# Lists of an expert's tokens made one expert at a time, beside the matmuls of the expert two places ahead

## The diff under test

The lists are made per expert. `ge`, `tile1`, `lo`, `found`, `idxf` and `kept` shrink to one expert's size, and `parts` becomes two buffers in turn. The seven comparisons with constants become one comparison with a row of bounds. The one-hot lanes of an expert are made in two halves. The 42 matmuls of a list (`find`) now write columns beside the output columns of a bank of `pd` rather than `pt`. Ahead of the first matmul of expert 0 only its own list is made; that of expert 1 is found between the two halves of expert 0's matmuls up; those of experts 2 to 7 are found in the second half of the matmuls down of the expert two places ahead, and VectorE prepares their one-hots between its weighings, one expert earlier. TensorE's wait on `s_fin` falls away. VectorE waits for the end of the gathers of experts 0 and 1 before it makes the lanes of the next expert.

```diff
-        parts = sb("parts", [SP_P, E8 * SP_C, 5, JT], bf16)
+        parts = [sb(f"parts{s}", [SP_P, SP_C, 5, JT], bf16) for s in range(2)]
...
@@ block.tensor
-            for e in range(E8):
-
-                pe.wait_ge(s_hl, e + 1)
-                for c in range(SP_C):
-                    last = V.matmul(pt[0:ROWT, 0 if e < 2 else 1, e * 5 * JT:(e + 1) * 5 * JT], hotlo[e % 2][:, c, :],
-                                    parts[:, e * SP_C + c, :, :].rearrange("p a b -> p (a b)"),
-                                    start=c == 0, stop=c == SP_C - 1)
-                last.then_inc(s_fd, 1)
-            pe.wait_ge(s_fin, 1)
+            def find(s, n):
+
+                pe.wait_ge(s_hl, n)
+                for c in range(SP_C):
+                    last = V.matmul(pd[0:ROWT, RT - 1 - s, C:C + 5 * JT], hotlo[s][:, c, :],
+                                    parts[s][:, c, :, :].rearrange("p a b -> p (a b)"), start=c == 0, stop=c == SP_C - 1)
+                last.then_inc(s_fd, 1)
...
-            def down(s, g, it, first):
+            def down(s, g, it, first, listed=None):
...
                 for j in range(RT):
                     if not (first and g == 0):
                         pe.wait_ge(s_oo, m0 + (g * RT + j - RT + 1))
+                    if listed is not None and j == RT - 1 - s:
+                        find(s, listed)
...
                 up(s, 0, it, first)
+                if first:
+                    find(1, 2)
                 pe.wait_ge(s_yt, n + 1)
                 up(s, 1, it, False)
+                if first:
+                    pe.wait_ge(s_ci, 2)
                 down(s, 0, it, first)
                 if more:
                     transposes(1 - s, None, it * 4 + (2 * s + 2), (it + s) * (16 * JT) + 16 * JT)
-                down(s, 1, it, False)
+                down(s, 1, it, False, it * 2 + (s + 3) if listed else None)
+            find(0, 1)
             transposes(0, 0, None, 16 * JT)
...
@@ block.vector
-            for j in range(JT + 1):
-                last = V.tensor_scalar(ge[:, :, j], flat(rank[:]), float(ROWT * j), None, ALU.is_ge)
-            po.then(last)
...
+            for j in range(JT + 1):
+                last = V.memset(bounds[:, j:j + 1], float(ROWT * j))
             po.then(last)
...
+            def split(s, e, ch):
+
+                wait(dve, s_hl, e)
+                wait(dve, s_fd, e + (-1))
+                r = one(rank, e)
+                ch.then(V.tensor_tensor(ge[:], r.unsqueeze(2).broadcast_to([SP_P, SP_C, JT + 1]),
+                                        bounds[:].unsqueeze(1).broadcast_to([SP_P, SP_C, JT + 1]), ALU.is_ge))
+                ch.mark(V.tensor_tensor(tile1[:], ge[:, :, 0:JT], ge[:, :, 1:JT + 1], ALU.subtract))
+                ch.then(V.tensor_reduce(lo[:], ge[:, :, 1:JT], AX.X, ALU.add))
+                ch.then(V.scalar_tensor_tensor(lo[:], lo[:], -float(ROWT), r, ALU.mult, ALU.add))
+
+            def spread(s, e):
+                V.tensor_scalar(parts[s][:, :, 0, :], tile1[:], tokp[:, 0:1], None, ALU.mult)
+                V.tensor_tensor(parts[s][:, :, 1, :], tile1[:], per_tile(tokc[:]), ALU.mult)
+                for n in range(3):
+                    V.tensor_tensor(parts[s][:, :, 2 + n, :], tile1[:], per_tile(one(sp3[:, n], e)), ALU.mult)
+
+            def lanes(s, h):
+                n, part = SP_C // 2, slice(h * (SP_C // 2), (h + 1) * (SP_C // 2))
+                last = V.tensor_tensor(hotlo[s][:, part, :], lo[:, part].unsqueeze(2).broadcast_to([SP_P, n, ROWT]),
+                                       lane[:].unsqueeze(1).broadcast_to([SP_P, n, ROWT]), ALU.is_equal)
+                if h == 1:
+                    last.then_inc(s_hl, 1)
+
+            def take_found(s, e, ch):
+                wait(dve, s_ci, e)
+                ch.then(V.tensor_copy(found[:].rearrange("p a j -> p (a j)"), pd[0:ROWT, RT - 1 - s, C:C + 5 * JT]))
+
+            def make_list(s, ch, scattered):
+                ch.mark(V.scalar_tensor_tensor(idxf[:], found[:, 0, :], float(SP_C), found[:, 1, :], ALU.mult, ALU.add))
+                ch.then(V.tensor_tensor(kept[:], found[:, 2, :], found[:, 3, :], ALU.add))
+                if scattered is not None:
+                    dve.wait_ge(s_sc, scattered)
+                V.tensor_copy(cidx[s][:], idxf[:])
+                V.tensor_tensor(ckept[s][:], kept[:], found[:, 4, :], ALU.add).then_inc(s_ci, 1)
...
+            def prepare(s, e):
+                split(s, e, ch)
+                spread(s, e)
+                for h in range(2):
+                    lanes(s, h)
+
+            prepare(0, 0)
+            split(1, 1, ch)
+            spread(1, 1)
+            dve.wait_ge(s_fd, 1)
+            take_found(0, 0, ch)
+            make_list(0, ch, None)
+            dve.wait_ge(s_g[0], 16 * JT)
+            for h in range(2):
+                lanes(1, h)
+            dve.wait_ge(s_fd, 2)
+            take_found(1, 1, ch)
+            make_list(1, ch, None)
+            dve.wait_ge(s_g[1], 16 * JT)
+            prepare(0, 2)
+
+            def expert(s, it, ch, listed, ahead):
+
+                e = it * 2 + s
+                dve.wait_ge(s_ci, e + 1)
                 for j in range(JT):
-                    dve.wait_ge(s_dn, m0 + (j + 1))
-                    V.tensor_scalar(oo[s][:, j, :], pd[0:ROWT, j % RT, 0:C], ckept[s][:, j:j + 1], None, ALU.mult).then_inc(s_oo, 1)
...
+                    dve.wait_ge(s_dn, it * (2 * JT) + (s * JT + j + 1))
+                    if listed and j == JT - 1 - s:
+                        take_found(s, e + 2, ch)
+                    weigh(s, it, j)
+                    if ahead and j == 0:
+                        split(1 - s, e + 3, ch)
+                    if ahead and j == 1:
+                        spread(1 - s, e + 3)
+                    if ahead and 2 <= j < 4:
+                        lanes(1 - s, j - 2)
+                if listed:
+                    make_list(s, ch, (e + 1) * (16 * JT))
...
```

More of the change, by code:

```diff
@@ L1041, in phase_experts @@
         ones, tri = sb("ones", [SP_P, SP_P]), sb("tri", [SP_P, SP_P])
-        ge = sb("ge", [SP_P, E8 * SP_C, JT + 1])
-        tile1 = sb("tile1", [SP_P, E8 * SP_C, JT])
-        parts = sb("parts", [SP_P, E8 * SP_C, 5, JT], bf16)
+        ge = sb("ge", [SP_P, SP_C, JT + 1])
+        tile1 = sb("tile1", [SP_P, SP_C, JT])
+        bounds = sb("bounds", [SP_P, JT + 1])
+        parts = [sb(f"parts{s}", [SP_P, SP_C, 5, JT], bf16) for s in range(2)]
         sp3 = sb("sp3", [SP_P, 3, E8, SP_C], bf16)
@@ L1048, in phase_experts @@
         tokp, tokc = sb("tokp", [SP_P, 1]), sb("tokc", [SP_P, SP_C])
-        lo = sb("lo", [SP_P, E8, SP_C])
+        lo = sb("lo", [SP_P, SP_C])
         lane = sb("lane", [SP_P, ROWT])
         hotlo = [sb(f"hotlo{s}", [SP_P, SP_C, ROWT], bf16) for s in range(2)]
[L1052 to L1055, removed]
+        found = sb("found", [ROWT, 5, JT])
+        idxf = sb("idxf", [ROWT, JT])
+        kept = sb("kept", [ROWT, JT])
         lnv = sb("lnv", [128, 2, CT])
@@ L1077, in phase_experts @@
         s_up, s_hid, s_dn, s_oo, s_sc = sem("up_done"), sem("hidden_ready"), sem("down_done"), sem("out_ready"), sem("scattered")
-        s_cst, s_fin = sem("consts"), sem("lists_ready")
+        s_cst, s_lst = sem("consts"), sem("list_chain")
         block = ctx.enter_context(nc.Block())
@@ L1238, in down, with expert @@
                     last.then_inc(s_dn, 1)
-            def expert(s, it, first, more):
+            def expert(s, it, first, more, listed):
                 pe.wait_ge(s_w[s], it * 48 + 48)
@@ L1249, in expert @@
                     transposes(1 - s, None, it * 4 + (2 * s + 2), (it + s) * (16 * JT) + 16 * JT)
-                down(s, 1, it, False)
+                down(s, 1, it, False, it * 2 + (s + 3) if listed else None)
+            find(0, 1)
             transposes(0, 0, None, 16 * JT)
             for s in range(2):
-                expert(s, 0, s == 0, True)
+                expert(s, 0, s == 0, True, True)
             with pe.Fori(1, E8 // 2 - 1) as it:
                 for s in range(2):
-                    expert(s, it, False, True)
+                    expert(s, it, False, True, True)
             for s in range(2):
-                expert(s, E8 // 2 - 1, False, s == 0)
+                expert(s, E8 // 2 - 1, False, s == 0, False)
         @block.vector
@@ L1329, in _ @@
             po.then(V.tensor_tensor(rank[:], rank[:], flag[:], ALU.add))
-            for j in range(JT + 1):
-                last = V.tensor_scalar(ge[:, :, j], flat(rank[:]), float(ROWT * j), None, ALU.is_ge)
-            po.then(last)
-            po.mark(V.tensor_tensor(tile1[:], ge[:, :, 0:JT], ge[:, :, 1:JT + 1], ALU.subtract))
-            po.then(V.tensor_reduce(flat(lo[:]), ge[:, :, 1:JT], AX.X, ALU.add))
-            po.then(V.scalar_tensor_tensor(lo[:], lo[:], -float(ROWT), rank[:], ALU.mult, ALU.add))
             po.then(V.tensor_copy(sp3[:, 0], score[:]))
@@ L1341, in _ @@
```

(30 more changed lines are left out.)

## What the kernel has to compute

```python
h = concat([tok(x), txt(x_txt)], axis=1)            # 32 x 165 tokens of 256 numbers
h = h + L0_attn(_layernorm(h))                      # RWKV layer
h = h + L0_ffn(_layernorm(h))                       # experts that choose their tokens
h = h + L1_attn(_layernorm(h))                      # delta rule
h = h + L1_ffn(_layernorm(h))                       # top-1 mixture

def L0_ffn(x, gate_w, ln_gamma, ln_beta, fc1s, b1s, fc2s, b2s):
    xf = x.reshape(-1, d)                            # 5280 tokens, d = 256
    k = 5280 // 8                                    # each of 8 experts takes 660 tokens
    scores = (tanh(xf @ gate_w.T) + 1.0) * 0.5
    vals, idx = jax.lax.top_k(scores.T, k)
    y = layernorm(xf[idx.T.reshape(-1)].reshape(k, 8, d), ln_gamma, ln_beta)
    h = gelu(einsum('knd,nfd->knf', y, fc1s) + b1s)  # 256 -> 1024
    o = einsum('knf,ndf->knd', h, fc2s) + b2s        # 1024 -> 256
    o = o * vals.T[:, :, None]
    return xf.at[idx.T.reshape(-1)].add(o.reshape(k * 8, d))
```

## Where the time went without the edit

| what | value |
|---|---|
| time, median of 3 (lowest to highest) | 2623.88 us (2621.22 to 2624.05) |
| profiled execution: its own time | 2616.57 us |
| profiled execution: span on the core | 2614.8 us |
| mean granted TensorE clock | 0.881 |
| busy PE / DVE / ACT / POOL, share of the span | 79% / 64% / 42% / 38% |

### Profiler output for the unedited kernel

The page is one execution under the profiler, slowest core; times in us unless marked ns, Lnnn a source line. Parts: engine busy times, 40 slices in busy tenths (PEclk is TensorE's granted clock), DMA queues, the critical chain, the costliest instruction groups (busy, mean ns, idle before and its releaser), DMA issues.

```text
span 2614.8 us, 27289 instructions
## 1 busy us (share of the span) xinstructions
PE 2070.2 (79%) x8174; PEld 1419.3 (54%) x8174; DVE 1672.7 (64%) x2243; ACT 1095.8 (42%) x2116; POOL 999.8 (38%) x790
## 2 busy tenths in 40 slices
PE   6799999999712899999334688788878887888878
PEld 4566666666402666666212455565556555555656
DVE  2788888888358300000159979778967887788721
ACT  1577787787500122222022343443344334433432
POOL 0000000000000524332247877667756866686620
PEclk7899999999955799999667798898888988999878
DMA  4000000000020023231222222022202221222000
GB/s 136 2 24 12 23 23 14 21 22 17 16 81 0 22 54 96 64 92 24 70 62 59 67 61 67 29 65 58 65 29 63 58 57 32 71 59 64 20 19 9
DMA packets 103608, 119.28 MB, mean 46 GB/s; under 512 B 34903, under 2 KB 93351, under 8 KB 101210
## 3 DMA queue, kind: packets, MB, share of 16 engines
q1 hardware_dynamic: 86534, 101.93, 13.7%
q0 software_dynamic: 11520, 10.85, 2.5%
q10 hardware_dynamic: 5460, 5.41, 0.7%
HBM read 68.60 MB, written 49.52 MB: 45 GB/s over the span
## 4 chain that ended last, share of the span: by engine, by line
PE 28%; ACT 10%; DVE 8%; issue 2%; ACTq 1%; POOL 1%; DMA 1%; SPq 0%; DVEq 0%; POOLq 0%
PE d_py L1842 13%; PE d_pj L1726 6%; ACT d_xw L1994 4%; PE d_py L1726 3%; PE d_pj L1835 2%; PE d_po L1902 2%; DVE d_state L2131 2%; DVE d_pk L2125 1%; DVE d_outer L2128 1%; DVE d_mk L2122 1%; PE d_pj L1724 1%; ACT d_pr L1944 1%; ACTq L2011 1%; ACT d_dd L1922 1%; PE d_py L1724 1%
## 5 line engine op out<-in xcount | busy, mean ns | idle before, releaser
L1659 POOL TENSOR_TENSOR d_mq<-d_state,d_qkvb 128x1024 f32<-128x1024 f32 x165 | 389.3, 2359 | 286.3 <-DVE d_state L2131 279.7
L1842 PE MATMUL d_py<-d_wex,d_xt 128*128 128x256 f32 x1344 | 360.8, 422 | 73.5 <-ACT d_xt L2002 73.5
L1842 PEld LDWEIGHTS d_py<-d_wex,d_xt 128*128 128x128 f32 x1344 | 275.9, 214 | 128.0 <-ACT d_xt L2002 88.8
L1667 POOL TENSOR_TENSOR d_fold<-d_mq 128x512 f32<-128x512 f32 x165 | 227.6, 1379 | 29.4 <-POOL d_mq L1659 18.6
L341 POOL COPY h<-imgs 128x148 f32 (+1 forms) x16 | 6.3, 399 | 603.8 <-DVE xh L907 585.5
L2131 DVE TENSOR_TENSOR d_state<-d_state,d_outer 128x1024 f32<-128x1024 f32 x165 | 225.5, 1367 | 9.7 <-POOL d_mq L1659 4.1
L2125 DVE TENSOR_REDUCE d_pk<-d_mk 128x64 f32<-128x1088 f32 x165 | 213.7, 1295 | 19.7 <-POOL d_mk L1645 6.8
L2122 DVE TENSOR_TENSOR d_mk<-d_state,d_pk 128x1024 f32<-128x1024 f32 x165 | 200.5, 1215 | 13.2 <-issue 9.0
L2128 DVE TENSOR_TENSOR d_outer<-d_u,d_pk 128x1024 f32<-128x1024 f32 x165 | 201.4, 1220 | 5.7
L2002 ACT ACTIVATE d_xt<-d_pj 128x512 f32<-128x512 f32 x168 | 95.1, 590 | 240.8 <-PE d_pj L1835 240.8
L1383 DVE TENSOR_SCALAR e_oo<-e_pd,e_ckept 110x256 f32<-110x256 f32 x48 | 23.2, 484 | 265.9 <-PE e_pd L1236 265.9
(11 more groups left out here) (284 smaller groups left out, 3892.6 us busy)
## 6 DMA issues: line engine op xcount, KB each, us to landing
proj_rows<-d_pr SPq DMA_DIRECT2D x42, 512.0 KB, 2.6
d_qkvb<-proj_rows SPq DMA_DIRECT2D x56, 384.0 KB, 6.9
e_w<-in_w SPq DMA_DIRECT2D x8, 1028.0 KB
e_w<-in_w SPq DMA_DIRECT2D x8, 1024.0 KB
d_h<-acc_rows SPq DMA_DIRECT2D x42, 128.0 KB
o_rows<-d_o SPq DMA_DIRECT2D x56, 96.0 KB, 2.0
d_otm<-o_rows SPq DMA_DIRECT2D x42, 128.0 KB, 2.2
out_dram<-d_outb ACTq DMA_DIRECT2D x41, 128.0 KB
```

Of the source, the lines that this page charges most:

```text
L1659: V.tensor_tensor(heads(mq[t % 2][:]), heads(S[:]), along_i(D[c.par][:, t, 0:HD]), ALU.mult).then_inc(s_mq, 1)
L1667: V.tensor_tensor(out, x[:, :, 0:DH // 2], x[:, :, DH // 2:], ALU.add).then_inc(s_fold, 1)
L1842: last = V.matmul(py[:, 0:C], xt[q % 2][:, n // CT, c, :], wex[:, c, e * C:(e + 1) * C], start=False, stop=q == 3 and n == 2 * CT - 1)
```

## Expected

The prediction took a serial chain before expert 0, then TensorE, to bound the kernel where the change acts. A head 43 us shorter plus 16 us of lists gave -27 us: 2597 us, between 2589 and 2611 us.

## Measured

Change in run time: -1.3%.

The changed kernel takes 2588.29 us (median; 2582.96 to 2592.44) against 2623.97 us for the kernel before (four executions of each): a ratio of 0.9865 with a 95% interval of 0.9852 to 0.9878, that is 35.7 us less. Its profiled execution took 2586.16 us with a span of 2584.4 us, 30.4 us under the span of before.

The account below looks back on a forecast made before the run.

Parts of the forecast that it names:

- The growth of the experts' stage: Once the experts run: seven lists added to TensorE's work, 16 us in all, or 29 us at the slow rate.
- only one expert's lanes and list would lie before the first gather: Head, before expert 0: one expert's preparation instead of eight, putting the first gather at 827.5 us, with ranks ready at 810.7 us.
- the gather would run undisturbed: Head, expert 0: six gathers at 1.39 us take 8.3 us, landing about 2 us; transposes near 838 us, 43 us earlier.
- The rival: Experts' loop: VectorE's preparation starves gathers, about 9 us late for each of six experts, +27 us, 2651 us; chance of slower 0.03.
- It adds seven lists to TensorE's full stream: Experts' stage: seven lists at about 2.3 us each lengthen TensorE's work by 16 us in all.
- The price of a list: Between the experts' matmuls: 2.3 us expected at clock 1.00, about half of the 4.1 us at clock 0.50.
- TensorE as full at clock 1.00: Experts' stage: TensorE busy 26.8 of 28 us at clock 1.00, so added lists lengthen it.

## Looking back

### Why the prediction was right in direction and 8.7 us too slow in size

The forecast was 2597 us, between 2589 and 2611 us; the changed kernel takes 2588.3 us, just below the range. The direction, the mechanism of the gain and its size in the head were right. The growth of the experts' stage was put too high, and the miss is more than noise: the gain of 35.7 us has an interval of 32 to 39 us, and 27 us were forecast.

**The main cause: TensorE starts expert 0 43.5 us earlier after the ranks.** In the kernel before, 70.4 us pass between the finished ranks and the first transposes; in the changed kernel 26.9 us, in two profiles each. The forecast said that only one expert's lanes and list would lie before the first gather and that the gather would run undisturbed, 43 us in all. That was right step by step: it put the first gather 16.8 us and the transposes 27.3 us behind the ranks, and 16.6 and 26.9 us were measured. Two things set the length of the old head: the held gather, and the wait for all eight lists. Putting lanes back beside the gather in the changed kernel, and nothing else, held the first indirect DMA for 24.5 us and cost 23.1 us of the head, so that 20 of the 43 us were left (2611.3 us, 0.9954 of before instead of 0.9865). Freeing the gather in the kernel before, and nothing else, gained nothing: the time rose to 2629.8 us, 1.0031 of before, because TensorE still waited for the lists of all eight experts.

Where the trace shows a VectorE operation holding an indirect DMA, the Trainium skill's page "SBUF — State Buffer", section "Who interferes with whom", says that a VectorE instruction with two SBUF inputs contends with a GpSimd instruction that reads SBUF. The trace agrees: the lanes have two SBUF inputs, the indirect DMA reads its list there, and it took 24.51 us beside them and 1.33 us without. Where VectorE's operations were short, of 0.2 to 0.5 us and some of them with two SBUF inputs as well, the indirect DMAs beside them kept 1.09 us, so how long one is held is not told by the inputs alone.

**The rival did not come.** The forecast's way to end slower was that VectorE's preparation would starve the gathers between the experts as well. It did not: the split, VectorE's four short operations of 0.2 to 0.5 us on one expert's ranks, runs beside the last two indirect DMAs of a gather, which keep 1.09 us each; the lanes come behind them, and the transposes start without a wait for them.

**The step that failed: "It adds seven lists to TensorE's full stream", 16 us in all, taken as the whole growth of the experts' stage.** The stage grew by 12.2 us in the first pair of profiles and by 8.9 us in the second. The price of a list was nearly right: 2.3 us were forecast, about half of the 4.1 us in the head, since the granted clock is 1.00 there instead of 0.50. Measured were 2.19 us, seven are 15.3 us, and running each list twice cost another 2.14 us for each. What failed is that the rest of the stage was taken to stay as it was. The forecast had read TensorE as full at clock 1.00 from one stretch of 28 us, while the mean from the first transposes to the last matmul of the stage was 0.98. Three of the eight experts of the kernel before had a group of 16 matmuls right behind the transposes that took 5.39 us instead of 3.71 us, with a granted clock of 0.66 in the 5 us around one of them. That is 1.68 us each.

All three profiles of kernels without lists between the experts' matmuls had three such groups; the changed kernel had one in its first profile and none in its second, which gives back 3.4 and 5.0 us. The matmuls up took 0.9 us more in the first pair and 0.7 us less in the second. With the 15.3 us of the lists that gives 12.8 and 9.6 us, against the measured 12.2 and 8.9 us. Whether the lists prevent the slow groups is not shown: the changed kernel with lanes put back beside the gather had two, one of them behind a list, and with each list run twice there were seven, five of them behind lists. What decides them stays open.

Of the 8.7 us between forecast and time, the stage explains 3.8 to 7.1 us and the head 0.5 us; the other 1 to 4 us are not located.

**The range was too narrow for what varies outside the change.** Its lower end, 8 us under the forecast, had no term of its own, and the measured time lies 0.7 us below it. The phase behind the experts took 1340 or 1347 to 1348 us, in profiles of both kernels, and the profile that the forecast read had the short one: its own time, 2616.6 us, lies 7 us under the median that the forecast subtracted from. The spans differ by 30.4 us between the first pair of profiles and by 37.3 us between the second; the head and the experts' stage make about -43.5 + 10.5 = -33 us, and the rest of the measured 35.7 us lies within the interval of the ratio, 32 to 39 us.

### What to carry to other kernels

Before work is moved out of a serial head, look for everything that ends near the end of that head: here a held gather and the last of eight lists ended within 5 us of each other (881.1 and 876.3 us). So freeing the gather alone was worth nothing, moving the lists with the gather still held was worth 20 us of the head, and both together 43 us. A filling task that costs 4.1 us at the low clock cost 2.2 us between dense matmuls, but look at the matmuls behind it as well: at twice the length the clock fell behind five of seven such tasks, at the single length behind one of 21. Add up what the stage already loses before you add to it, since that loss need not stay. And give a range room for the difference between two profiles of the same kernel, here 8.7 us.

### What the runs showed of the hardware that was not expected

A chain of five sets of lanes without gaps, on VectorE, held the first indirect DMA to the end of the chain in both kernels where it lay beside one (24.58 and 24.51 us). But where a gather was already running when the lanes began, one indirect DMA got through in each operation: in the kernel before with the first gather freed, the last four indirect DMAs of expert 1 took 4.57 to 4.78 us each beside lanes of 4.9 us. Why the first is held longer is not shown. The short operations of the split, beside which an indirect DMA took 1.09 us, held none.

TensorE's granted clock fell inside a stream that had no gap: a list of 84 matmuls with 30 columns kept the engine busy for 4.4 us at 1.00, and the matmuls behind it ran at a mean of 0.71 for some 6 us; five of seven such lists were followed by a slow group. Of the 21 lists of 42 such matmuls, 2.26 us each, in three profiles, one was followed by a fall (0.71 in the 5.9 us behind it, in the changed kernel with lanes beside the gather). The Trainium skill's page "TensorE: Matmul & The Clock Gate", section "What's actually happening", names the two levels, 1.2 and 2.4 GHz, and ties them to how busy the engine has been; the trace agrees on the levels (0.50 and 1.00), and here the fall came behind narrow matmuls that left no idle time in the record. The run that doubled the lists does not separate their width from their length.
